# Attention and ternary feed-forward layer on 8 cores: the first pass's stores on GpSimd's DMA queue, and a quarter of the final addition on GpSimd

## The diff under test

The 32 stores of first-pass results are issued by GpSimd, at the same steps and with the same waits, ahead of that step's reloads and tile stores. At the end GpSimd adds the last quarter (512 of 2048 columns) of each chunk's residual as soon as VectorE has normalised the chunk; VectorE adds the third quarter first, then the first half, and SyncE stores the second half before the first.

```diff
--- before.py
+++ after.py
@@ -603,7 +603,8 @@
     s_mr, s_mtp = SEM("max_ready"), SEM("max_transposed")
     s_dg, s_bc, s_bcc = SEM("diag_ready"), SEM("bcast_mm"), SEM("bcast_copied")
     s_q8, s_xq = SEM("q_int8"), SEM("q_bf16")
-    s_fv, s_fr, s_fo = SEM("final_var"), SEM("final_rstd"), SEM("final_sum")
+    s_fv, s_fr, s_fn = SEM("final_var"), SEM("final_rstd"), SEM("final_normed")
+    s_fo = [SEM(f"final_sum{h}") for h in range(3)]
     s_yst = [SEM(f"y_stored{i}") for i in range(2)]
 
     def used(step):
@@ -1569,14 +1570,15 @@
         def final_sum(g, c):
             v.wait_ge(s_fr, 4 * g + c + 1)
             tok = own(v.tensor_scalar(out=y_t[g][c], in0=y_t[g][c], scalar1=mvy[g][:, c, 0:1],
-                                      scalar2=rstdy[g][:, c:c + 1], op0=OP.subtract, op1=OP.mult))
+                                      scalar2=rstdy[g][:, c:c + 1], op0=OP.subtract, op1=OP.mult), s_fn)
             v.wait_ge(s_x1l[1 + c], 16) if g else v.wait_ge(s_x1l[0], 16 * CPG)
             if g == 0 and c >= 2:
                 v.wait_ge(s_yst[c % 2], 32)
             own.need(tok)
-            for h in range(2):
-                own(v.tensor_tensor(out=out_t[4 * g + c][h], in0=y_t[g][c][:, h * 1024:(h + 1) * 1024],
-                                    in1=x1_t[g][c][:, h * 1024:(h + 1) * 1024], op=OP.add), s_fo)
+            own(v.tensor_tensor(out=out_t[4 * g + c][1][:, 0:512], in0=y_t[g][c][:, 1024:1536],
+                                in1=x1_t[g][c][:, 1024:1536], op=OP.add), s_fo[1])
+            own(v.tensor_tensor(out=out_t[4 * g + c][0], in0=y_t[g][c][:, 0:1024],
+                                in1=x1_t[g][c][:, 0:1024], op=OP.add), s_fo[0])
 
         def beside(step):
             for x in XF:
@@ -1943,11 +1945,6 @@
                 s.activation(out=P2[g][:, 2 * h + i, :], in_=ps[4 + u % 3][:, 0:512],
                              func=AF.Copy).then_inc(s_hbe, 1)
 
-        def save_hidden(g, q):
-            s.wait_ge(s_hbe, max(HB["first", g, 4 * q + i] for i in range(4)) + 1)
-            s.dma_start(out=hid_d[g][q * 512:(q + 1) * 512, :].rearrange("(j p) f -> p j f", p=128),
-                        in_=P2[g][:, 4 * q:4 * q + 4, :]).then_inc(s_hst[g], 16)
-
         def absolute(x, j):
             s.wait_ge(s_fw, x.b_fw + j + 1)
             if j >= 2:
@@ -1973,8 +1970,6 @@
                     hadamard_out(x, step - x.had[0])
                 elif step in x.had:
                     second_out(x.n - 2, step - x.had[0])
-            for g, q in SAVE_AT.get(step, ()):
-                save_hidden(g, q)
 
         def beside_last(step):
             for x in XF:
@@ -2116,6 +2111,11 @@
                 p.dma_start(out=copy_of(j.what), in_=early_tile(j.early)
                             ).then_inc(s_es[j.slot], 16)
 
+        def save_hidden(g, q):
+            p.wait_ge(s_hbe, max(HB["first", g, 4 * q + i] for i in range(4)) + 1)
+            p.dma_start(out=hid_d[g][q * 512:(q + 1) * 512, :].rearrange("(j p) f -> p j f", p=128),
+                        in_=P2[g][:, 4 * q:4 * q + 4, :]).then_inc(s_hst[g], 16)
+
         def load_hidden(g, o):
             if o < 2:
                 p.wait_ge(s_hst[g], 16 * 16)
@@ -2126,12 +2126,27 @@
                         ).then_inc(s_hld[o], 16)
 
         for step in range(-1, NSTEP):
+            for g, q in SAVE_AT.get(step, ()):
+                save_hidden(g, q)
             for x in XF[2:]:
                 for o in range(8):
                     if step == (x.t_load if o < 2 else x.had[4 * (o - 2)] + 2):
                         load_hidden(x.n - 2, o)
             for j in jobs_of_step(step):
                 store_tile(j)
+
+        def final_part(g, c):
+            p.wait_ge(s_fn, g * CPG + c + 1)
+            p.wait_ge(s_x1l[1 + c], 16) if g else p.wait_ge(s_x1l[0], 16 * CPG)
+            if g == 0 and c >= 2:
+                p.wait_ge(s_yst[c % 2], 32)
+            p.tensor_tensor(out=out_t[4 * g + c][1][:, 512:1024], in0=y_t[g][c][:, 1536:2048],
+                            in1=x1_t[g][c][:, 1536:2048], op=OP.add).then_inc(s_fo[2], 1)
+
+        for g in range(NG):
+            for c in range(CPG):
+                final_part(g, c)
+
     def sync_program(y):
         def load_x(n):
             c = x_chunk(n)
@@ -2208,8 +2223,10 @@
 
         def store_y(g, c):
             r = (g * CPG + c) * 128
-            for h in range(2):
-                y.wait_ge(s_fo, (g * CPG + c) * 2 + h + 1)
+            for h in (1, 0):
+                y.wait_ge(s_fo[h], g * CPG + c + 1)
+                if h:
+                    y.wait_ge(s_fo[2], g * CPG + c + 1)
                 y.dma_start(out=y_out[r:r + 128, h * 1024:(h + 1) * 1024], in_=out_t[4 * g + c][h]
                             ).then_inc(s_yst[c % 2], 16)
```

## The computation

```python
x = x + layernorm(attn(layernorm(x)))      # gated linear attention, D = 2048
x = x + layernorm(ffn(layernorm(x)))       # ternary feed-forward, 2048 -> 8192 -> 2048

def h_bitlinear(x, w):
    xq = act_quant(fwht(x))                # Walsh-Hadamard transform, then 8 bits per token
    wq = weight_quant(w)                   # -1, 0, 1 times mean(abs(w))
    return einsum('bsh,oh->bso', xq, wq)

gate = h_bitlinear(hidden_states, w_gate)
up = h_bitlinear(hidden_states, w_up)
return h_bitlinear(silu(gate) * up, w_down)   # a transform of length 8192 ahead of w_down
```

## Baseline

| | |
|---|---|
| time, median of 3 runs | 2247.69 us (2241.21 to 2327.21) |
| profiled execution: its time, span of its slowest core | 2252.46 us, 2250.6 us |
| spans of the eight cores | 2227.7 to 2250.6 us |
| busy: TensorE / ScalarE / VectorE / GpSimd | 94% / 56% / 47% / 4% |
| GpSimd's queue: share of 16 DMA engines, bytes | 15.2%, 80.88 MB |
| ScalarE's queue: share, bytes | 6.6%, 47.20 MB |
| SyncE's queue: share, bytes | 59.6%, 441.23 MB |
| stores of first-pass results: issues, size, median to landing | 32, 512 KB, 22.3 us |
| read-back of `tern_gu`: issues, size, median to landing | 52, 256 KB, 6.4 us |

### Profiler output for the unedited kernel

The page is one execution under the profiler, slowest core; times in us unless marked ns, Lnnn a source line. Parts: engine busy times, 40 slices in busy tenths (PEclk is TensorE's granted clock), DMA queues, the critical chain, the costliest instruction groups (busy, mean ns, idle before and its releaser), DMA issues.

```text
span 2250.6 us, 30730 instructions; the slowest of 8 cores (2227.7 to 2250.6 us)
## 1 busy us (share of the span) xinstructions
PE 2114.6 (94%) x10392; PEld 987.8 (44%) x10392; DVE 1067.2 (47%) x1581; ACT 1266.1 (56%) x1436; POOL 89.3 (4%) x160
## 2 busy tenths in 40 slices
PE   4899999999889898999999999999798999999998
PEld 2444445555444343444444444444343444444443
DVE  4665143455545958344453443342255764740125
ACT  4633664344436588887776665665465586640231
POOL 1000000000000001000000000000001011100000
PEclk9999999999899999999999999999899999999999
DMA  8679799979865289999999999999878799822346
GB/s 290 218 224 271 197 244 252 223 206 226 204 149 186 75 270 324 325 344 334 339 340 331 327 327 328 322 327 293 262 262 293 271 288 330 306 78 75 119 148 224
DMA packets 112437, 571.26 MB, mean 254 GB/s; under 512 B 11741, under 2 KB 28381, under 8 KB 55966
## 3 DMA queue, kind: packets, MB, share of 16 engines
q1 hardware_dynamic: 62574, 441.23, 59.6%
q0 software_dynamic: 16112, 80.88, 15.2%
q10 hardware_dynamic: 33600, 47.20, 6.6%
HBM read 547.37 MB, written 55.57 MB: 268 GB/s over the span
## 4 chain that ended last, share of the span: by engine, by line
PE 77%; DVE 7%; DMA 7%; issue 4%; ACT 4%; DVEq 0%; ACTq 0%; SPq 0%; POOLq 0%
PE ps L1080 35%; PE ps L1088 17%; PE ps L845 4%; PE ps L866 4%; PE ps L950 2%; PE ps L811 2%; PE ps L736 2%; PE ps L823 2%; PE ps L786 2%; DMA tq<-tern_gu 1%; PE ps L1010 1%; DMA wfb<-wut 1%; PE ps L1019 1%; DMA wq_s<-wq 1%; PE ps L1027 1%
## 5 line engine op out<-in xcount | busy, mean ns | idle before, releaser
L1080 PE MATMUL ps<-xq,tq 128*128 128x512 bf16 x4096 | 914.7, 382 | 19.2 <-DMA tq<-tern_gu 14.4
L1080 PEld LDWEIGHTS ps<-xq,tq 128*128 128x128 fp8e4 x4096 | 402.2, 98 | 511.5 <-issue 39.2
L1088 PE MATMUL ps<-tq,P 128*128 128x512 fp8e4 x2048 | 449.7, 380 | 4.6 <-DVE P L1647 2.3
L1890 ACT ACTIVATE wfb<-wfb,small 128x2048 int8<-128x2048 f32 x192 | 383.0, 1999 | 104.2 <-PE ps L1088 46.3
L1691 ACT ACTIVATE wfb<-wfb 128x2048 f32<-128x2048 f32 x173 | 329.7, 1906 | 120.9 <-DMA wfb<-wut 63.6
L1088 PEld LDWEIGHTS ps<-tq,P 128*128 128x128 bf16 x2048 | 200.3, 98 | 247.9 <-issue 8.9
L1429 DVE TENSOR_SCALAR tq<-wfb 128x2048 fp8e4<-128x2048 int8 x176 | 214.7, 1222 | 180.9 <-ACT wfb L1890 90.4
L1647 DVE SCALAR_TENSOR_TENSOR P<-ps,small,P 128x512 f16<-128x512 f32 x128 | 96.0, 751 | 268.1 <-PE ps L1080 267.9
L1936 ACT ACTIVATE P<-ps 128x512 f16<-128x512 f32 x128 | 71.9, 592 | 130.2 <-PE ps L1019 120.8
L2015 ACT ACTIVATE sig_scr<-P 128x512 f16<-128x512 f16 x128 | 75.8, 619 | 93.6 <-DVE P L1640 89.2
L1624 DVE TENSOR_TENSOR P<-P,sig_scr 128x512 f16<-128x512 f16 x128 | 53.6, 419 | 150.3 <-ACT sig_scr L2015 150.3
(11 more groups left out here) (189 smaller groups left out, 1798.2 us busy)
## 6 DMA issues: line engine op xcount, KB each, us to landing
wfb<-wgt SPq DMA_DIRECT2D x128, 1024.0 KB, 10.1
wfb<-wut SPq DMA_DIRECT2D x128, 1024.0 KB, 12.9
wfb<-wdt SPq DMA_DIRECT2D x128, 1024.0 KB, 10.6
hid<-P ACTq DMA_DIRECT2D x32, 512.0 KB, 22.3
P<-hid POOLq DMA_DIRECT2D x16, 1024.0 KB, 10.6
tq<-tern_d ACTq DMA_DIRECT2D x64, 256.0 KB, 2.8
tern_gu<-tq POOLq DMA_DIRECT2D x52, 256.0 KB, 8.2
tq<-tern_gu ACTq DMA_DIRECT2D x52, 256.0 KB, 6.4
```

Source lines behind the costliest of these rows:

```text
L1080: mm = t.matmul(out=ps[k % 4][:, 0:512], lhsT=tq[e.slot][:, j, :], rhs=xq[g][:, j, :], start=(j == 0), stop=(j == 15))
L1088: mm = t.matmul(out=ps[bank][:, 0:512], lhsT=XQ_DST[2 + g][k4][:, kk * 512 + tok * 128: kk * 512 + tok * 128 + 128], rhs=w[:, kk * 512:(kk ...
L1890: s.activation(out=w.bitcast(I8T)[:, 0:D], in_=w, func=AF.Copy, scale=is_col[:, m:m + 1]).then_inc(s_wsc, 1)
```

## Measured

Change in run time: +0.28%.

The change makes the kernel slower by a little: median of ten runs 2252.23 us against 2246.91 us, ratio 1.0028 with a 95% interval of 1.0017 to 1.0038, so 3.8 to 8.5 us are lost. (The ratio compares undisturbed runs; in the others one die's cores show a lower granted clock.) The profiled execution took 2252.3 us, its slowest core, core 5, 2250.7 us.

The account below looks back on a forecast made before the run. The prediction took TensorE, busy for 94% of the span, as the bound. It summed 2247.7 - 6 (read-back) - 2 (end) to about 2240 us, with 2229 to 2252 us eight times in ten.

Parts of the forecast that it names:

- The read-back of tiles queues behind the stores on ScalarE's queue: Turn from shared gate/up tiles to group 1's read-back: moving stores saves 4 us on an ordinary core, 6 on the slowest.
- the slowest core's wait of 14.4 us: TensorE's single wait for a read-back tile before group 1; forecast to shrink, not vanish, as the hidden-value reload follows the stores.
- A quarter is worth 0.59 us per chunk: Final residual addition: VectorE's two additions take 2.36 us, so giving GpSimd a quarter takes 0.59 us from every chunk.
- VectorE's lag of 1.44 us: At the last chunk VectorE starts its statistics 1.44 us late, behind with earlier chunks; the forecast had this lag go.
- 2.0 us at the end: Saving forecast after the last matmul: 1.44 us of lag plus 0.59 us from the shorter last addition.
- VectorE's remaining 1.77 us: Time of VectorE's additions left in the last chunk; GpSimd's quarter had to end within it for the 2.0 us saving.
- The strongest way to a slower kernel: GpSimd's queue lands stores some 15 us later, second pass waits for hidden values, time near 2257 us; slower given 0.02.

## Review

### Why the prediction was wrong

**What happened.** The main cause of the loss is that GpSimd's residual addition and VectorE's residual additions do not run at the same time. VectorE's 1,024 columns took 1.18 us before the change and 2.17 us beside GpSimd's 512 columns. They end 1.08 us after GpSimd's addition whether that has 512 or 768 columns. So handing over 0.59 us of work from VectorE bought GpSimd's slower version of it, about 1.0 us, in series: 2.78 us of additions per chunk against 2.36 us. A chunk then takes 5.37 us in place of 4.95 us. TensorE delivers one every 5.18 us, so VectorE, which used to catch up from chunk to chunk, now falls behind. From ScalarE's last copy to the start of VectorE's last statistics it is 3.0 to 3.2 us late on every core, where before it was 0.1 to 0.6 us late on seven cores and 1.44 us on the eighth. With this half of the change alone, the time from TensorE's last matmul to the end was 13.0 us against 9.8 us. With the same pieces and order but all of it on VectorE, it was 10.3 us; with GpSimd's addition delayed until VectorE's were done, VectorE's 1,024 columns were back at 1.22 us.

A second cost appears only with both halves of the change. GpSimd now works to the very end, and its program closes with a drain, which lasts 7.59 us from the start of its last addition and ends 2.0 us after SyncE has seen the last store land. With the stores left on ScalarE's queue the drain lasts 5.14 us and hides behind the last store. With the last chunk added by VectorE alone, SyncE's wait fell from 2.0 to 0.2 us and the end came 12.7 us after the last matmul, against 14.6 us. Together the two costs are 14.6 - 9.8 = 4.8 us, inside the measured loss of 3.8 to 8.5 us; what may remain of it is not explained.

**The read-back of tiles queues behind the stores on ScalarE's queue, so moving them saves 6 us on the slowest core.** This step failed: nothing was saved. The stores did get out of the way and landed sooner (median 11.8 us, 22.3 us before), but TensorE still waited 4.4 to 6.9 us a core for tiles read back, against 4.7 to 6.7 us on seven of the eight cores before. With the stores moved and nothing else changed, the ratio was 0.9994 (0.9979 to 1.0010). With the stores left on ScalarE's queue and only the final addition changed, the wait was 3.3 to 5.7 us. The rows behind this step showed a store ahead of a late read-back, not that the store delayed it. The same trace of the kernel before speaks against it:

```profile
1559.17 30.68 DMA tq<-tern_gu
```

```profile
1566.48 1.07 POOL L2124 DMA_DIRECT2D P<-hid  x2 [42.50 <-DMA hid<-P]
```

The read-back issued at 1559.17 landed at 1589.85 (first row, from the chain of work). GpSimd's first reload, which waits until all stores of the group have landed, went out at 1566.48 (second row, from the timeline). So the stores had landed 23.4 us before the tile came, and of the 30.7 us that it took at most the first 7.3 us can have been spent behind them. After the change a read-back with no store on its queue took 28.49 us to land, in a stretch where the DMA engines are busy for 0.99 of the time. That the weight loads and reloads of this stretch are what it waits for is likely, but was not tried. The step had also drawn on the slowest core's wait of 14.4 us, which no other core of that execution showed, and which did not come back with either placement of the stores. The Trainium skill has a rule for this step ("DMA: Bandwidth & Descriptors", section "Issuing engines are not separate DMA queues"): DMAs from any issuing engine end on the same 16 DMA engines and interleave, so another queue saves only issue time. The kernel's time agrees (0.9994 with the stores moved alone); that the stores themselves landed in half the time is not in that rule, and it bought nothing.

**A quarter is worth 0.59 us per chunk, which removes VectorE's lag of 1.44 us and shortens the last addition: 2.0 us at the end, if GpSimd's quarter ends within VectorE's remaining 1.77 us.** This step failed too, and it is the one that made the kernel slower. The condition was the wrong one. GpSimd's quarter did end in time (1.60 us), but VectorE stood still meanwhile, and the sign turned: not 2.0 us gained, but 3.2 us lost, and 1.6 us more by the drain. The Trainium skill has the rule ("SBUF — State Buffer", section "SBUF: two separate sides"): VectorE and GpSimd share a pair of SBUF ports under an exclusive lock, which an operation of VectorE with two SBUF inputs takes against an operation of GpSimd that reads SBUF, and the loser waits for the whole instruction. The trace agrees: 1.08 us of VectorE's addition are left when GpSimd's ends, at both sizes, and statistics with one SBUF input beside GpSimd's addition keep their 0.69 us.

The 2.0 us were also the slowest core's alone. These rows are core 0 of the same execution before the change:

```profile
2229.83 0.69 ACT L1901 ACTIVATE xq<-ps,deq 128x512 f16<-128x512 f32 x1 [2.53 <-PE ps L1088]
2230.62 0.69 DVE L1563 BATCH_NORM_STATS2 bstw<-xq 128x6 f32<-128x512 f16 x1
...
2233.29 2.36 DVE L1578 TENSOR_TENSOR P<-xq,P 128x1024 f32<-128x1024 f16 x2
```

The last copy ends at 2230.52 and VectorE starts at 2230.62: there is hardly a lag to remove. VectorE's last addition ended 5.1 to 5.6 us after the last copy on seven cores, and 6.5 us on the slowest. With GpSimd's addition delayed until VectorE's were done it ended 4.6 us after the copy on cores 0 to 3, and the lag was 0.1 us. So VectorE's own part of the step does come true, 1.9 us on the slowest core but 0.5 to 1.0 us on the others; GpSimd's quarter and its drain then stood behind it.

**The strongest way to a slower kernel: the stores land some 15 us later on GpSimd's queue, and with them the reload of the hidden values.** The stores landed sooner, and the reload came no later: the first group's first reload was issued at 1552.7 to 1561.8 us, before at 1553.1 to 1566.5 us. The kernel became slower at the other end.

### What to carry to other kernels

Before work is shared between VectorE and GpSimd, look at what VectorE does in the same microsecond: an addition of two SBUF tensors there is put in series with GpSimd's, and the sum of both counts, not the longer one. Where VectorE idles or computes statistics from one input, the same GpSimd work held up neither engine here; as the last work of the program it still cost time, because its closing drain came last. And a transfer that stands in front of a late one has not been shown to delay it; compare several cores, and look at the share of the DMA engines in that stretch, before counting a queue as the cause. A size read from the slowest core of one execution, as the 14.4 us and the 1.44 us were, has to be looked for on the other cores too.

### What the runs showed of the hardware that was not expected

GpSimd's closing drain is long, and it is still there long after its last DMA. In the kernel before the change it took 8.4 to 11.7 us on the eight cores, right behind the last DMA of its queue, off the path. Behind an addition some 290 us after that DMA, it still took 5.14 - 1.60 = 3.5 us, and 7.59 - 1.60 = 6.0 us with 32 more DMAs of 512 KB issued on that queue. With GpSimd's addition later it was 7.15 - 1.15 = 6.0 us again, and with 768 columns 7.81 - 1.81 = 6.0 us. What it does in this time, and whether the number of DMAs or of their packets sets it, the runs do not tell.

A duration of GpSimd or VectorE in a timeline row holds the waiting for the other engine: the same 512 columns read 1.60 us beside VectorE's additions and 1.15 us apart from them.
